# A macaron block on eight cores: the order of the first copies, statistics and the half bias

**Profile.** One profiled execution on the slowest core, in us unless ns is written; L12 is line 12 of the kernel. 1 busy time (PEld: TensorE's weight loads), 2 busy tenths in 40 slices (PEclk: granted clock), 3 DMA queues, 4 the chain that ended last, 5 costly groups with the idle time before them and its releaser, 6 DMA issues.

```text
span 40.4 us, 1205 instructions; the slowest of 8 cores (39.2 to 40.4 us)
## 1 busy us (share of the span) xinstructions
PE 35.9 (89%) x431; PEld 27.4 (68%) x431; DVE 27.2 (67%) x78; ACT 19.5 (48%) x56; POOL 19.7 (49%) x43
## 2 busy tenths in 40 slices
PE   1999999999999999899996999999999999996400
PEld 1241897887945934689694879898989969683200
DVE  0000246919899999999987989985646478969600
ACT  0003919582332957995997213062535383663100
POOL 4830008999999779960099800000505325934000
PEclk9999999999999999999999999999999999999995
DMA  0379768989610000000000000000000000002140
GB/s 0 37 226 320 119 143 269 257 279 283 254 57 0 0 0 0 0 0 16 8 8 0 0 0 0 16 0 0 0 0 16 0 0 0 8 0 65 49 142 4
DMA packets 2454, 2.60 MB, mean 64 GB/s; under 512 B 400, under 2 KB 2064, under 8 KB 2448
## 3 DMA queue, kind: packets, MB, share of 16 engines
q1 hardware_dynamic: 1584, 1.59, 15.4%
q10 hardware_dynamic: 864, 0.93, 7.8%
HBM read 2.26 MB, written 0.26 MB: 62 GB/s over the span
## 4 chain that ended last, share of the span: by engine, by line
PE 38%; DVE 21%; issue 13%; DMA 11%; POOL 5%; ACT 3%; SPq 1%; DVEq 0%; POOLq 0%
DMA x_o<-x_own 11%; PE psum L817 8%; PE psum L837 5%; PE psum L823 5%; PE psum L848 4%; POOL kr_p L248 4%; DVE mu L492 3%; DVE x_p L481 3%; PE psum L778 3%; DVE bn_o L464 3%; PE psum L764 3%; DVE x_o L481 2%; DVE tc_o L507 2%; PE psum L727 2%; PE psum L830 2%
## 5 line engine op out<-in xcount | busy, mean ns | idle before, releaser
L261 POOL TENSOR_TENSOR y<-o_gated,rstd 128x256 f32<-128x256 f32 x4 | 2.5, 615 | 8.8 <-DVE rstd L569 8.8
L554 DVE TENSOR_TENSOR probs<-psum,causal 128x512 f32<-128x512 f32 x8 | 5.0, 683 | 0.5 <-PE psum L764 0.4
L817 PE MATMUL psum<-v_o,probs 128*64 128x33 f32 x128 | 4.5, 224 | 0.0
L682 PE MATMUL psum<-const-bfloat16-1.0 128*128 128x512 bf16 x8 | 3.6, 628 | 0.8 <-PEq L995 0.8
L817 PEld LDWEIGHTS psum<-v_o,probs 128*64 128x64 f32 x128 | 4.1, 138 | 0.1
L772 PE MATMUL psum<-wvg,x1t_o 128*128 128x512 f32 x8 | 3.8, 602 | 0.0
L202 POOL TENSOR_TENSOR xm_o<-x_o,bn_o 128x256 f32<-128x256 f32 x2 | 1.2, 614 | 3.8 <-DVE bn_o L464 3.8
L309 ACT ACT_TABLE_LOAD x1 | 1.3, 1283 | 3.7 <-issue 3.7
L456 DVE TENSOR_SCALAR neg_im<-front_im_t 128x128 f32<-128x128 f32 x1 | 0.2, 226 | 4.1 <-DMA front_im_t<-front_im 4.1
L823 PE MATMUL psum<-state,qcs 128*128 128x132 f32 x16 | 2.9, 302 | 0.0
L375 ACT ACTIVATE osq<-psum 128x264 f32<-128x264 f32 x4 | 1.6, 390 | 2.5 <-PE psum L823 2.5
(11 more groups left out here) (128 smaller groups left out, 91.3 us busy)
## 6 DMA issues: line engine op xcount, KB each, us to landing
tab_p<-keys_pre SPq DMA_DIRECT2D x1, 512.0 KB, 8.5
wvg<-w_vg SPq DMA_DIRECT2D x1, 256.0 KB, 6.6
cos_sin<-turns ACTq DMA_DIRECT2D x1, 256.0 KB, 8.9
out<-res SPq DMA_DIRECT2D x4, 64.0 KB, 1.7
wqk<-w_qk ACTq DMA_DIRECT2D x1, 192.0 KB, 6.8
front_im_t<-front_im ACTq DMA_DIRECT2D x1, 128.5 KB, 3.3
front_re_t<-front_re SPq DMA_DIRECT2D x1, 128.0 KB, 2.7
x_o<-x_own SPq DMA_DIRECT2D x1, 128.0 KB, 4.4
```

The lines of the kernel that those rows point to most:

```text
L261: tt(heads(y[:, t, :]), og[:, t, :, :], rstd[:, t, :].rearrange("p (h o) -> p h o", o=1).to_broadcast([128, HEADS, VAL]), ALU.mult).then_i ...
L554: tt(probs[:, pair, r, :, :, :], ps_sc[pair][r].rearrange("p (t f i) -> p t f i", t=2, f=2), causal[:].rearrange("p (o u i) -> p o u i", o ...
L682: mm(ps[:], bright[:, 0:128], bright, start=True, stop=True)
L817: mm(ps_o[t][i:i + QUERIES, h * VA:(h + 1) * VA], probs[:, pair, r, n, f, i:i + QUERIES], v_o[:, t, h, :], start=(h == 0), stop=True, skip ...
```

**Timings so far.**

| | before |
|---|---|
| time, median of 3 | 42.1 us (41.85 to 42.21) |
| time of the profiled execution | 42.12 us |
| its span, slowest core (4) | 40.4 us |
| spans of the 8 cores | 39.2 to 40.4 us |
| granted TensorE clock, by core | 0.983 to 1.0 |
| busy: PE, DVE, ACT, POOL | 35.9, 27.2, 19.5, 19.7 us |

**Computes.**

```python
def ffn(x):                                   # a linear map in the frequency domain
    y = real(ifft(fft(x) @ (w_real + 1j * w_imag)))
    return y + bias

x = x + 0.5 * ffn(layernorm(x))
x = x + attn(layernorm(x))                    # retention, 8 heads, decay mask, silu gate, wo
x = x + 0.5 * ffn(layernorm(x))
```

**Modification.** No operation is added, removed or resized; calls change places on three engines. On ACT the copy of the first factor goes ahead of the first root; the copy of the first transposed pair goes ahead of the second root, and the half bias' copy behind it. On DVE the copy of the second factor goes ahead of the statistics of the second pair and of the two reciprocals. On PE the half bias goes behind the second factor and the first pair's transposition.

```diff
@@ ACT
+            first_copy()
             own_sd(0)
-            first_copy()
+            transposed(xt_o, ps_xto, 0, s_xto_ps, s_xto)
+            own_sd(1)
             half_bias()
-            own_sd(1)
-            transposed(xt_o, ps_xto, 0, s_xto_ps, s_xto)
             transposed(xt_o, ps_xto, 1, s_xto_ps, s_xto)
             matrix_centered()
@@ DVE
             negative()
             stats(x_o, bn_o, 0, s_xo0, 16, s_bn1o)
+            second_copy()
             stats(x_o, bn_o, 1, s_xo1, 16, s_bn1o)
             own_inverse(0)
             own_inverse(1)
-            second_copy()
             stats(x_p, bn_p, 0, s_xp0, 16, s_bn1p)
@@ PE
             first_factor()
-            half_bias()
             second_factor()
             transposed(x_o, ps_xto, 0, s_xo0, 16, s_xto_ps)
+            half_bias()
             transposed(x_o, ps_xto, 1, s_xo1, 16, s_xto_ps)
             matrix_centered()
```

**Forecast.** The prediction took the factors' way to m_c as the path where the change acts, then POOL's unbroken work as the limit; an earlier mu gave the likeliest 42.1 - 0.6 = 41.5 us, range 41.0 to 42.2.

**After the run.** The kernel now needs 0.74% more time.

| | before | after |
|---|---|---|
| time, median | 42.14 us (20 runs, 41.7 to 43.41) | 42.52 us (20 runs, 41.94 to 45.12) |
| ratio to before | | 1.0074, 95% interval 1.0038 to 1.011 |
| profiled execution | 42.12 us, span 40.4 (core 4) | 41.94 us, span 40.2 (core 5) |
| spans of the cores in it | 39.2 to 40.4 us | 39.4 to 40.2 us |

The kernel became slower by 0.7%, some 0.3 us. The ratio compares undisturbed executions only, so it is not that of the two medians. The profiled execution of after is by chance its fastest, so its time against that of before shows nothing; what it shows is in which order things wait. It is best read core by core, since the cores differ in when their loads land.

What follows compares the result with a forecast made beforehand.

Steps and rivals of the forecast that it cites:

- The second statistics move 0.27 later, the half bias to about 7.25 on ACT: At POOL's inputs: second statistics 0.27 us later, half bias about 7.25; POOL wants them at 6.83 and 7.38, both just arrive.
- The path to slower: At POOL's inputs: half bias or second statistics 0.2 to 0.3 us late, POOL's unbroken work shifts, kernel takes 42.35 us.
- m_c, the matrix made from the two factors, comes 0.4 to 0.5 us earlier: On PE: L707 starts near 6.9 instead of 7.36, so m_c and the first transform come 0.4 to 0.5 us earlier.
- DVE gains about 0.1 us at the residual of x_p: On DVE: the residual needs xhb_p from POOL, first half ending near 10.60, and starts at 10.76; only about 0.1 us gained.
- small mu operations of DVE wait for POOL's running one: On DVE: mu asked for 0.1 us earlier, at 12.80, slips in ahead of ks_o and ends near 12.95 instead of 13.93.
- The predicted gain of 0.5 to 0.7 us: On DVE behind mu: second statistics and inverse variances move up to 0.95 us earlier; POOL's work limits this to 0.5 to 0.7.

**Why the prediction was wrong.**

It forecast 41.5 us, 1.4% faster. Measured: 42.52 us against 42.14, slower by 0.74% (0.38 to 1.1%), outside the range by 0.3 us.

The main cause: the change puts both inputs of POOL's first long stretch of work, `xhb_o`, behind PE's second factor. On DVE the copy of that factor was put ahead of the statistics of the second pair. The copy can only run when PE has made the factor, from weights that on most cores land after x_o; the statistics, whose data are there, wait behind it. And the half bias, which PE made ahead of the second factor, now comes behind it, and its copy on ACT behind a root that waits for the same statistics. Behind xhb_o POOL runs 6.5 us without a break, and all that follows on the core hangs on the end of that run.

Each of the two alone makes POOL late. With this one copy moved in the kernel before, and nothing else, POOL stood up to 1.38 us ahead of its second operation and the kernel became slower by 1.05% (0.49 to 1.61%). With the half bias alone moved, POOL waited up to 1.25 us for it; the time of the slowest core does not resolve the loss (ratio 1.0021, 0.9972 to 1.0069), but the mean span over the cores grew by 0.27 us (0.19 to 0.34). With both copies early but behind both statistics, and the half bias where it was, the loss was gone (ratio 0.999, 0.9944 to 1.0035).

In the change the two hide each other, and they do not add up. With the second statistics put back ahead of the copy, POOL waited up to 1.34 us for the half bias, and the ratio was still 1.004 (0.9993 to 1.0087). An estimate for the traced core of the change: by x_o alone POOL could have begun xhb_o at 6.68 (its statistics began at 4.94, and where x_o lands last POOL begins 1.74 us behind that); with the later half bias alone at 7.08 (1.12 us behind the second factor's end at 5.96, the least that was seen with the statistics put back); it began at 7.34. So the larger part of the delay, 0.40 us, is the half bias, and the last 0.26 the copy. Neither move taken back alone undoes the loss.

Point by point:

- "The second statistics move 0.27 later, the half bias to about 7.25 on ACT; POOL wants them at 6.83 and 7.38, so both just arrive." This is the step that failed. It prices two moves at nothing because POOL needs their results no sooner. It was read off one core, the slowest of one execution, on which x_o happened to land last: its statistics began at 5.64, after the first factor was done (5.41). There the copy finds its factor nearly ready and costs its own 0.27 us. In the two traces this order of arrival is the rarer one: x_o's statistics began after the first factor's end on 2 of 8 cores before and on 1 of 8 after. On the others the copy makes DVE wait for PE: the gap ahead of POOL's second operation was 0.26 to 1.01 us on six of the eight cores of after and 0.13 on a seventh, and absent on all eight before. The half bias, which by the prediction just arrived, was the next to be late on them. The time is that of the slowest core, so what looked like a rescue for the late core is a new bound for the others: where x_o landed before the first factor was done, the end of ks_o, the last operation of POOL's unbroken run, came 7.58 to 8.55 us after that factor before (mean 8.05, six cores), and 8.35 to 8.60 us after it with the change (mean 8.43, seven cores).
- The path to slower was named (the half bias or the second statistics reach POOL 0.2 to 0.3 us late, all its unbroken work shifts, 42.35 us) and is what came, with 42.52 us. Its loss of 0.25 us is near the measured 0.3. That is in part luck: POOL's gaps were larger (0.26 to 1.01 us on six cores), and part of them was swallowed, since in the kernel before POOL stood again later on six cores, up to 0.50 us for x_p's statistics alone. What was wrong is that this path was taken for the unlikely one.
- That m_c, the matrix made from the two factors, comes 0.4 to 0.5 us earlier: too much, and only where x_o lands last. There m_c started 2.24 and 2.25 us behind the first statistics before and 1.98 after, so 0.26 earlier. Where the factors came last, its best case was 2.09 us behind the first factor in both kernels: PE does the same work between the two, only in another order.
- That DVE gains about 0.1 us at the residual of x_p: that 0.1 never existed. The residual starts 0.85 to 0.87 us behind the start of POOL's xhb_p on all eight cores after and on the two cores before that POOL bounded, so the gap of some 0.16 us behind the first half of xhb_p, which the prediction took for slack of DVE's, is part of the handover. The reading that POOL's work limits this stretch was right and was not carried through: DVE then cannot be early anywhere behind it.
- That small mu operations of DVE wait for POOL's running one, and one asked for earlier slips in ahead of ks_o: the mechanism held, the condition did not come about. In the change the operation still started 0.06 us behind ks_o (12.86 against 12.80) and ended with it. Asked for ahead of one more statistic, so some 0.4 us earlier, it ended 0.02 us behind kc_o, the POOL operation ahead of ks_o, and the kernel came to 0.9981 of the time before (0.9936 to 1.0027), from 1.0074. The predicted gain of 0.5 to 0.7 us for this was about the right size too: the stretch behind ks_o, up to POOL's first kr_p, shrank from 6.22 to 6.24 us to 5.67 to 5.69. It rested on the 0.1 us above.

**What to carry to other kernels.**

In a program that each engine runs strictly in order, an operation that can wait goes ahead of another only if its input surely comes first; here a copy of 0.29 us was put ahead of statistics whose data were there, and with that copy alone moved the wait it brought along was up to 1.4 us. When several loads land at scattered times, lay the order out for every order of arrival, and read all cores of the trace, not just the slowest: the core that one execution shows as slowest may be one of the few that the change does not harm. When an operation needs two inputs and both were moved, put each back by itself: here either one alone kept POOL waiting, so the wait that the trace named was only the last 0.26 us of the delay. And before an advance is followed downstream, look for an engine that runs without a break: what arrives early at its output gains nothing, and what arrives late at its input is paid, less what the engine would have waited for something else later.

**What the runs showed of the hardware.**

In these traces a DVE operation of 128x2 elements whose tensors all lie in SBUF (mu) ended with the POOL operation that was running, and got in before POOL's next one where it was already waiting. On core 2 of the kernel before, POOL ended xhb_p at 10.58, only 0.06 us after mu had started, and had nothing ready to follow; mu took 0.22 us, the least seen in the two kernels:

```profile
10.52 0.22 DVE L492 SCALAR_TENSOR_TENSOR mu<-zmean,half_bias_centered,bn_o 128x2 f32<-128x2 f32 x1
...
10.82 0.61 POOL L218 TENSOR_TENSOR mu_b<-half_bias_centered,mu 128x256 f32<-128x256 f32 x1 [0.24 <-DVE mu L492]
```

Asked for just after ks_o had begun it took 1.01 to 1.03 us, and on all 16 cores of the two kernels it ended 0.02 us after ks_o. Asked for while kc_o ran, with ks_o still to come, it took 0.46 to 0.47 us on all eight cores of the kernel that asks for it earlier and ended 0.02 us after kc_o, with POOL's next operation starting on its usual beat. The residuals of 128x128, which read one tensor from PSUM, took 0.32 to 0.35 us beside POOL's work. The Trainium skill, page "SBUF — State Buffer", section "Who interferes with whom", says that a DVE instruction with two SBUF inputs contends with a GpSimd instruction that reads SBUF, that this is an exclusive lock, and that the order of issue decides which of the two is blocked. These traces agree.

The loads land at scattered times on the 8 cores of one execution: x_o's first statistics began between 4.12 and 5.64 us before and between 4.30 and 5.11 after, and the first factor ended on PE between 4.55 and 5.99 before and between 4.65 and 5.26 after. That scatter, and not only the work, decides which core is the slowest.

PE's second factor (L693 and L695) took 0.91 us on core 5 after (5.05 to 5.96), 0.61 us on core 4 before (5.52 to 6.13) and 1.06 us on core 2 before (5.48 to 6.54), with a granted clock of 1.00 in all three stretches. It matters here: with the statistics put back ahead of the copy, the four cores on which POOL waited longest for the half bias (0.74 to 1.34 us) are those on which the second factor took 1.05 to 1.06 us. Why it differs is left open.
